# A grouped convolution on sixteen 32x32 tiles from resident x, and attention projections of q and k without halves

## The edit

In attention the halves of x and w go: q and k are projected from `xn` and `w` in float32, each product in two halves of 64 output channels; ScalarE writes x once instead of twice, GpSimd's subtraction goes, and so do the transfers into `x_rows`. The grouped convolution subtracts the mean from x in place on GpSimd, and TensorE reads x directly: sixteen products per tap, one for each of four quarters of channels and four tiles of 384 tokens, each with 32x32 weights, nine taps per group of 1,536 tokens, four banks. Taps at the border write only the columns and rows that exist. ScalarE evacuates a bank of 128x384 per quarter, and each goes to DRAM in one transfer. y in DRAM now has the order of x. The batch norm gives the mean back to x while it adds (GpSimd by a subtraction of its own, VectorE within its add), and holds two halves of y in place of three.

```diff
             def project_in(q, i):
-                pe.wait_ge(s["xn_hi"], q + 1)
-                pe.wait_ge(s["xn_lo"], q + 1)
+                pe.wait_ge(s["xn"], q + 1)
...
                 for m in (2, 3, 0, 1):
                     out = (ps_q, ps_k)[m // 2][:, m % 2 * QUAD:(m % 2 + 1) * QUAD]
-                    cols = slice(m * P, (m + 1) * P)
-                    last = split_product(nc, out, w_hi[:, cols], w_lo[:, cols], xn_hi[i][:, :],
-                                         xn_lo[i][:, :])
+                    for half in range(2):
+                        part = slice(P // 2 * half, P // 2 * (half + 1))
+                        last = nc.tensor.matmul(out[part, :], w[:, m * P + P // 2 * half:m * P + P // 2 * (half + 1)],
+                                                xn[i][:, :], start=True, stop=True)
...
-def conv1_stage(sh, w_dram, b_dram, x_rows, y_dram):
+def conv1_stage(sh, w_dram, b_dram, y_dram):
...
+            for g in range(groups):
+                for r in range(4):
+                    sp.wait_ge(s["y_kept"], 4 * g + r + 1)
+                    sp.dma_start(y_dram[quarter(r), g * C1_SPAN:(g + 1) * C1_SPAN].rearrange("j (c n) -> c j n", c=C1_T),
+                                 y[:, g % Y_RING, r, :]).then_inc(y_out[g % Y_RING], 16)
...
         @block.gpsimd
         def _(pool):
...
+            for g in range(groups):
+                b = g // C1_GROUPS
+                at = sh.x[:, g * C1_SPAN:(g + 1) * C1_SPAN]
+                nc.gpsimd.tensor_scalar(at, at, sh.gshift[:, b:b + 1], None, ALU.add).then_inc(s["centred"], 1)
...
+                for r in range(4):
+                    act.wait_ge(s["conv"], 4 * g + r + 1)
+                    nc.scalar.activation(y[:, g % Y_RING, r, :], sh.bank[4 * (g % 2) + r][:, 0:TILE], ACT.Identity,
+                                         scale=scale[:, r * B + b:r * B + b + 1], bias=bias[:, r:r + 1])\
+                        .then_inc(s["y_kept"], 1)
...
+            taps = [(0, 0)] + [(dy, dx) for dy in (0, -1, 1) for dx in (-1, 0, 1) if dy or dx]
+            for g in range(groups):
...
+                pe.wait_ge(s["centred"], g + 1 if at == C1_GROUPS - 1 else g + 2)
...
+                for n, (dy, dx) in enumerate(taps):
+                    c0, c1 = max(0, -dx), SIDE - max(0, dx)
+                    for r in range(4):
+                        for c in range(C1_T):
+                            top = C1_ROWS * at + TR * c
+                            r0, r1 = max(0, -dy - top), TR - max(0, top + TR + dy - SIDE)
+                            out = sh.bank[4 * (g % 2) + r][quarter(c), 0:TILE].rearrange("p (r c) -> p r c", c=SIDE)
+                            last = nc.tensor.matmul(
+                                out[:, r0:r1, c0:c1], w[quarter(r), dy + 1, dx + 1, :],
+                                image[quarter(r), top + r0 + dy:top + r1 + dy, c0 + dx:c1 + dx], start=n == 0,
+                                stop=n == len(taps) - 1, skip_group_check=True)
...
                 if by_pool(n):
+                    nc.gpsimd.tensor_scalar(x_of(n), x_of(n), minus_mean(n), None, ALU.subtract)\
+                        .then_inc(s["uncentred"], 1)
                     pool.wait_ge(s["relu"], n + 1)
-                    nc.gpsimd.tensor_tensor(rows_of(n), rows_of(n), y[:, n // FIT % 3, n % FIT, :, :], ALU.add)\
-                        .then_inc(s["by_pool"], 1)
+                    pool.wait_ge(s["uncentred"], n // 3 + 1)
+                    nc.gpsimd.tensor_tensor(x_of(n), x_of(n), y_of(n), ALU.add).then_inc(s["by_pool"], 1)
...
-                    nc.vector.tensor_tensor(rows_of(n), rows_of(n), y[:, n // FIT % 3, n % FIT, :, :], ALU.add)\
+                    nc.vector.scalar_tensor_tensor(x_of(n), y_of(n), minus_mean(n), x_of(n), ALU.subtract, ALU.add)\
                         .then_inc(s["by_dve"], 1)
```

More of the change, by code:

```diff
@@ L54, in constants @@
     out[:, C_GAVG:C_GAVG + P] = (c[:, None] // 4 == c[None] // 4) * 0.25
-    rows, own = np.arange(OUT_P), np.arange(2 * P - CB)
-    out[:OUT_P, C_SAME:C_SAME + OUT_P] = (rows[:, None] % CB == rows[None] % CB) / np.float32(FIT)
-    out[:OUT_P, C_OWN:C_END] = (rows[:, None] % CB == own[None] - (P - CB)) / np.float32(FIT)
+    own = np.arange(2 * P - QUARTER)
+    out[:, C_SAME:C_SAME + P] = (c[:, None] % QUARTER == c[None] % QUARTER) / np.float32(4)
+    out[:, C_OWN:C_END] = (c[:, None] % QUARTER == own[None] - (P - QUARTER)) / np.float32(4)
     return out
@@ L378, in step @@
                 spread(n + 2, j % 2)
[L379 to L383, removed]
             all_steps(sp, prologue, step, lambda row: None)
-            sp.wait_ge(s["gathered"], 16 * ROW_COPIES * (B - 1))
             sp.wait_ge(kbd_in[0], 128 * (last_step // 2))
@@ L455, in normalise_x @@
                 wait(act, s["v"], q - 1)
[L456 to L459, removed]
+                nc.scalar.activation(xn[i][:, :], sh.x[:, bass.ds(col, QUAD)], ACT.Identity,
+                                     scale=sh.gscale[:, bass.ds(image, 1)],
+                                     bias=sh.gshift[:, bass.ds(image, 1)]).then_inc(s["xn"], 1)
             def keep_v(q, k):
@@ L748, in conv1_stage @@
-def conv1_stage(sh, w_dram, b_dram, x_rows, y_dram):
+C1_T = 4
+C1_ROWS = C1_T * TR
+C1_SPAN = C1_T * TILE
+C1_GROUPS = IMG // C1_SPAN
+QUARTER = P // 4
+Y_RING = 3
+def conv1_stage(sh, w_dram, b_dram, y_dram):
     nc, B = sh.nc, sh.images
-    units = B * BLOCKS_C
-    halves, tiles = 2 * units, 4 * units
-    w_cols = BLOCKS_C * 3 * OUT_P
+    groups = B * C1_GROUPS
     with ExitStack() as ctx:
[L756 to L767, removed]
-        s = {n: sh.sem(f"c1_{n}") for n in (
[L769 to L778, removed]
@@ new lines, in conv1_stage @@
+        w = sh.sb(ctx, "c1_w", [P, 3, 3, QUARTER])
+        bias = sh.sb(ctx, "c1_bias", [P, 4])
+        scale = sh.sb(ctx, "c1_scale", [P, 4 * B])
+        pick = sh.sb(ctx, "c1_pick", [P, 4, 4, QUARTER])
+        y = sh.sb(ctx, "c1_y", [P, Y_RING, 4, TILE])
+        scale_ps = sh.bank[7][:, 0:4 * B]
+        s = {n: sh.sem(f"c1_{n}") for n in (
+            "w_in", "b_in", "picked", "spread", "tables", "centred", "conv", "y_kept", "counted")}
+        y_out = [sh.sem(f"c1_y_out{i}") for i in range(Y_RING)]
@@ L780, in conv1_stage, with quarter @@
+        def quarter(i):
+            return slice(QUARTER * i, QUARTER * (i + 1))
         block = ctx.enter_context(nc.Block())
@@ L783, in _ @@
         def _(sp):
-            sp.dma_start(w, w_dram).then_inc(s["w_in"], 16)
+            sp.dma_start(w[:, :, :, :].rearrange("p a b m -> p (a b m)"), w_dram).then_inc(s["w_in"], 16)
             sp.dma_start(bias[:, :], b_dram).then_inc(s["b_in"], 16)
[L787 to L809, removed]
@@ L810, in _ @@
-            for i in range(2):
-                sp.wait_ge(y_out[i], 16 * (units // 2))
+            for g in range(groups):
[3 more added lines that the diff above has]
+                                 y[:, g % Y_RING, r, :]).then_inc(y_out[g % Y_RING], 16)
+            for i in range(Y_RING):
+                sp.wait_ge(y_out[i], 64 * ((groups - i + Y_RING - 1) // Y_RING))
@@ L813, in _ @@
         @block.gpsimd
         def _(pool):
[L815 to L819, removed]
-                pool.wait_ge(x_in[u % 2], 16 * (u // 2 + 1))
-                for n, (r, g) in enumerate(((0, 0), (SPAN - 1, GROUPS - 1))):
-                    part = slice(CB * ROW_AT.index(r), CB * (ROW_AT.index(r) + 1))
-                    wait(pool, s["padded"], 2 * u + n)
-                    nc.gpsimd.tensor_copy(raw[part, u % 2, g, :], mean[part, column(u)].broadcast_to([CB, SIDE]))\
-                        .then_inc(s["padded"], 1)
+            for g in range(groups):
+                b = g // C1_GROUPS
+                at = sh.x[:, g * C1_SPAN:(g + 1) * C1_SPAN]
+                nc.gpsimd.tensor_scalar(at, at, sh.gshift[:, b:b + 1], None, ALU.add).then_inc(s["centred"], 1)
@@ L827, in _ @@
         @block.scalar
         def _(act):
-            act.wait_ge(s["w_in"], 16)
-            for cb in range(BLOCKS_C):
-                nc.scalar.activation(w_hi[:, cb], w[:, cb], ACT.Copy).then_inc(s["w_hi"], 1)
-            act.wait_ge(s["zeroed"], 1)
             act.wait_ge(s["tables"], 1)
             act.wait_ge(s["b_in"], 16)
-            def hi(h):
-                if h >= halves:
-                    return
-                u = h // 2
-                if h % 2 == 0:
-                    act.wait_ge(x_in[u % 2], 16 * (u // 2 + 1))
-                    act.wait_ge(s["padded"], 2 * (u + 1))
-                wait(act, s["conv"], 2 * (h - C1_RING + 1))
-                nc.scalar.activation(ring_hi[:, h % C1_RING, :, 1:1 + SIDE],
-                                     raw[:, u % 2, h % 2 * HALF:(h % 2 + 1) * HALF, :], ACT.Identity,
-                                     bias=minus[:, column(u)]).then_inc(s["hi"], 1)
@@ L848, in keep_y @@
-            def keep_y(t):
-                u, g = t // 4, t % 4 * 4
```

(188 more changed lines are left out.)

64 lines of the change are left out of this document (14 added, 50 removed).

## The computation

```python
x = x + attention(gn(x))      # q, k, v: 128x128 products; windows of 64 tokens, 8 heads; softmax; projection
x = x + grouped(gn(x))
x = x + stack2(gn(x))
x = x + stack3(gn(x))

def grouped(x, w, b, gamma, beta):            # 32 groups of 4 channels, 3x3 taps
    y = conv_general_dilated(x, w, (1, 1), 'SAME', feature_group_count=32) + b
    mean, var = jnp.mean(y, axis=(0, 1, 2)), jnp.var(y, axis=(0, 1, 2))
    return relu((y - mean) * rsqrt(var + 1e-05) * gamma + beta)
```

## Baseline

| what | before |
|---|---|
| median time of 3 runs | 2578.72 us |
| profiled execution, its own time | 2577.2 us |
| its span | 2575.3 us |
| TensorE matmul busy | 2034.6 us (79%) |
| VectorE busy | 1765.8 us (69%) |
| ScalarE busy | 1322.1 us (51%) |
| GpSimd busy | 1072.2 us (42%) |
| bytes moved by the dynamic queue | 262.17 MB |

### One profiled run, no edit

One profiled execution on the slowest core, in us unless ns is written; L12 is line 12 of the kernel. 1 busy time (PEld: TensorE's weight loads), 2 busy tenths in 40 slices (PEclk: granted clock), 3 DMA queues, 4 the chain that ended last, 5 costly groups with the idle time before them and its releaser, 6 DMA issues. The chain is left out here.

```text
span 2575.3 us, 63837 instructions
## 1 busy us (share of the span) xinstructions
PE 2034.6 (79%) x24134; PEld 1222.4 (47%) x24134; DVE 1765.8 (69%) x3549; ACT 1322.1 (51%) x2849; POOL 1072.2 (42%) x1400
## 2 busy tenths in 40 slices
PE   5588878887888888866788106999998389999996
PEld 4466656655665566545677102444443133333332
DVE  5588888888888888943455794666676445665653
ACT  6577767766776777633455432444443034333330
POOL 0488878887888888820000222222220031111100
PEclk8799999999999999967899557999999689999997
DMA  8200002200320032035444772244443323444434
GB/s 250 67 22 22 22 20 69 72 22 20 81 59 22 21 81 60 20 91 169 171 174 174 303 312 102 63 139 143 135 133 116 106 79 100 127 116 122 134 90 108
DMA packets 316088, 266.18 MB, mean 103 GB/s; under 512 B 198800, under 2 KB 291600, under 8 KB 314640
## 3 DMA queue, kind: packets, MB, share of 16 engines
q1 hardware_dynamic: 315792, 262.17, 32.7%
HBM read 104.48 MB, written 100.66 MB: 80 GB/s over the span
## 5 line engine op out<-in xcount | busy, mean ns | idle before, releaser
L1300 POOL TENSOR_SCALAR l_x<-l_x,l_scale,l_shift 128x384 f32<-128x384 f32 x192 | 156.3, 814 | 599.7 <-PE banks L1527 599.7
L436 POOL TENSOR_TENSOR at_prob<-at_prob,at_inv 128x512 f32<-128x512 f32 x288 | 294.5, 1044 | 107.5 <-DVE at_inv L581 105.0
L505 ACT ACTIVATE at_prob<-at_prob 128x512 f32<-128x512 f32 x288 | 182.0, 632 | 270.3 <-DVE at_prob L571 270.3
L1490 PE MATMUL banks<-l_a,l_taps 128*32 128x384 f32 x3456 | 310.6, 490 | 8.4 <-ACT l_r L1350 8.4
L1505 PE MATMUL banks<-l_above,l_taps 128*32 128x384 f32 x1728 | 307.0, 488 | 3.5 <-ACT l_above L1364 1.8
L1505 PE MATMUL banks<-l_below,l_taps 128*32 128x384 f32 x1728 | 305.7, 488 | 0.0
L1360 ACT ACTIVATE l_above<-l_below 96x384 f32<-96x384 f32 x144 | 75.5, 525 | 416.4 <-DVE l_below L1433 416.4
L1433 DVE SCALAR_TENSOR_TENSOR l_below<-banks,l_b,l_old 128x384 f32<-128x384 f32 x144 | 88.9, 618 | 218.4 <-PE banks L1505 188.5
L1419 DVE COPY l_old<-l_a 32x384 f32<-32x384 f32 x576 | 208.5, 362 | 26.1 <-ACT l_a L1337 14.9
L415 POOL TENSOR_TENSOR at_turn<-at_turn,at_tables 128x256 f32<-128x256 f32 x292 | 219.5, 774 | 1.0 <-ACT at_turn L476 1.0
L568 DVE TENSOR_REDUCE at_top<-banks 128x8 f32<-128x512 f32 x240 | 163.7, 682 | 74.0 <-PE banks L652 73.4
(11 more groups left out here) (163 smaller groups left out, 4747.4 us busy)
## 6 DMA issues: line engine op xcount, KB each, us to landing
l_x<-x_mid SPq DMA_DIRECT2D x48, 768.0 KB, 4.1
l_rows<-l_r SPq DMA_DIRECT2D x768, 48.0 KB, 2.0
c_raw<-x_rows SPq DMA_DIRECT2D x32, 768.0 KB
at_k_bd<-at_k SPq DMA_DIRECT2D x1168, 16.0 KB, 1.8
load_raw<-in_x SPq DMA_DIRECT2D x36, 512.0 KB, 4.5
x_rows<-x_res SPq DMA_DIRECT2D x24, 768.0 KB, 4.7
y<-c_y SPq DMA_DIRECT2D x32, 576.0 KB
bn_y<-y SPq DMA_DIRECT2D x8, 2304.0 KB, 13.8
```

The source lines that it names most:

```text
L436: nc.gpsimd.tensor_tensor(prob[i][p][:, :, :], prob[i][p][:, :, :], inv[i][p][:, :].unsqueeze(2).broadcast_to([P, HEADS, WIN]), ALU.mult). ...
L505: nc.scalar.activation(prob[j % 2][p][:, :, :], prob[j % 2][p][:, :, :], ACT.Exp).then_inc(s["exped"], 1)
L1490: last = nc.tensor.matmul(grid(acc(k)[block_rows(c), :]), e[:, dy + 1, dx, :], a[:, k % A_RING, rows_, dx:dx + SIDE], start=(dy, dx) == TA ...
```

## Expected

Transfers bounded the grouped convolution before, TensorE after the change. 2578.7 - 153 (convolution) - 4 (batch norm) - 5 (attention) = 2417 us, rounded to 2415 us, range 2375 to 2475 us.

## On the chip

Faster: a run takes 3.7% less time than it did.

With the change the kernel takes 2482.53 us (median of 4 runs, 2477.88 to 2485.16) against 2578.71 us of the kernel before: the ratio is 0.9628, with a 95% interval of 0.9604 to 0.9653. The profiled execution took 2484.1 us, its span is 2482.3 us.

A forecast was written before the change was run, and what follows sets the result against it.

The forecast's parts named there:

- the forecast's 5.76 us: Grouped convolution: nine taps of 0.64 us for one group of 1,536 tokens; 24 groups make 138 us.
- If sixteen tiles overlap like four, a tap takes 0.64 us: Grouped convolution on TensorE: sixteen 32x32 tiles overlap as four 128*32 tiles do, eight records of 384 columns in 0.64 us.
- the transfers that go: Grouped convolution: transfers bound its 302 us; without the gather and its loads TensorE is left, 149 us, 153 us less.
- The centring of two groups before the first product: Head of the grouped convolution: GpSimd centres two groups first, eight times 0.814 us, 6.5 us.
- the clock's rise and the last evacuation: Grouped convolution: 4 us added for both, within its forecast 149 us.
- its two effects: Attention: full precision lengthens the projection's key half, GpSimd loses an operation before k's copies; nearly cancelling, 5 us less.
- The batch norm was to gain 4 us: Batch norm: fewer small products at its head, one more subtraction on GpSimd; 4 us less.
- The way to the slower side: Grouped convolution: only four tiles run at once, about 2830 us, or eight, 2555 us; slower by over 0.2% had chance 0.05.

## Afterwards

### Why the forecast had the direction and missed the size

The main cause of the gain: the grouped convolution without gather, loads and halves takes 216.5 us in place of 302.4 us, 86 of the 93 us by which the profiled spans differ. With the old projections of the attention put back and the new convolution kept, the kernel took 2495.69 us, 0.965 of the kernel before, against 0.963 with the whole change. Which of gather, loads and halves weighs most no run separates.

The main cause of the miss lies in the same stage: the products took 205 us, where the forecast had 138 us; one tap, sixteen products for a group of 1,536 tokens, took 0.95 us (8.52 / 9) and not 0.64 us. What sets that pace is the supply of instructions: TensorE gets 256 of them per 3.78 us there, the new products need 13,824, and 54 blocks of 3.78 us are 204 us. The supply is not the whole distance to the forecast. In a loop, where no instructions had to be brought, a group still took 7.37 us: of the 2.76 us per group above the forecast's 5.76 us, the stops for instructions make 1.15 us, and 1.61 us stay without them, with a cause that is open.

**"If sixteen tiles overlap like four, a tap takes 0.64 us": they do overlap, but the term, 138 us for 24 groups, was too small.** A product in float32 runs as two records, here called its passes. Straight after a stop, the first passes of sixteen products started between 1202.533 and 1202.642, and their second passes between 1202.851 and 1202.985, 0.32 us later: all sixteen tiles run at once. But most products of the next tap start only from 1203.393 on, 0.86 us behind the first ones; over the stage a tap without a stop (no pause over 0.26 us between two starts) takes 0.84 us in the median. The granted clock is 1.00 of full speed from 1180 to 1280 us, so the clock is not the reason. The forecast priced the columns alone. A row of four tiles finished eight records in 0.64 us, sixteen instructions with the weight loads; sixteen tiles need 64 in the same 0.64 us, four times the rate, and nothing in that row says that they can be had. The supply brings 256 per 3.78 us, 43 per 0.64 us. With half the columns in every product the stretch from the first product to the last evacuation fell only from 207.2 to 199.4 us; with each product cut in two, the same columns in all, it rose to 405.3 us. In this stage, in straight code, the time goes with the instructions.

**What the stop is.** A packet of instructions is asked for, lands 1.07 us later, TensorE goes on 1.40 us after the landing, and 1.31 us after that the next is asked for. In all six runs with straight code the three took 1.07 to 1.16, 1.36 to 1.40 and 1.20 to 1.31 us, read where a stop of 0.3 us or more follows a packet; that is so for nearly all packets, but with the quarter of channels changing at every product for only 30 of 53. With the stores left out a packet still took 1.08 us, so the stores are not what makes it late. With the same products in a loop no packet came after the first round, the stops went, and a group took 7.37 in place of 8.52 us. The Trainium skill, page "Runtime: NRT & Kernel Launch", section "Instruction fetch mechanics", has instructions refilled in blocks of 16 KiB, 256 instructions, and calls the cost of crossing a block "mostly hidden". The trace agrees on the block (54 packets, 0.88 MB) and differs on the cost: in this stage it is not hidden.

**What would have been left.** Without stops a group still took 7.37 us, not 5.76 us. Products times their 0.32 us give 12.5 busy tiles on average (288 x 0.32 / 7.37), with the stops 10.8 (288 x 0.32 / 8.52). The Trainium skill, page "TensorE: Matmul & The Clock Gate", section "Measured speedup vs the span model", gives 10.6x for a packing of sixteen tiles; the 10.8 here is near that figure, the 12.5 above it, and neither is the full sixteen. What holds the last 1.6 us per group is open. It is spread over the taps: in the loop most starts follow each other after 17 ns or less, and in every tap there is a pause of 0.10 to 0.27 us between two starts. It is no fixed time per instruction: with half the columns in straight code a tap without a stop takes 0.55 us in the median, and not 0.84 us. With the quarter of channels changing at every product the stretch stayed at 207.2 us and a tap without a stop at 0.84 us, so nothing shows that this order would help. And the stores of y came next: in the loop they let a group pass every 7.85 us, so that the stores of 24 groups take 188 us whatever TensorE does. Three groups fit between evacuation and store, so the evacuations ended earlier, after 183.9 us, and the batch norm then waited for the stores; TensorE also started 9 us later in that run, and the kernel took 2482.24 us, as with the change. The forecast counted the transfers that go, and put no price on the store that stays.

**The other terms.** The centring of two groups before the first product was put at 6.5 us from an operation of 384 columns; from its start to the first product it measured 8.7 us (1115.87 to 1124.54). For the clock's rise and the last evacuation 4 us were counted; the last evacuation ended 1.7 us behind the last product (1329.99 to 1331.71). Attention was forecast 5 us shorter since its two effects seemed to cancel. The stage became 13.8 us shorter in the two profiles; the same code takes 1016 to 1029 us from run to run, and with the halves put back it took 1039.4 us. So the removed operations seem to weigh more than the longer full-precision products, by more than I counted; it is one profile with the halves put back, and the ratios of the two kernels to the one before, 0.9628 (0.9604 to 0.9653) and 0.965 (0.9618 to 0.9682), do not settle it. The batch norm was to gain 4 us and lost 0.9 us in the two profiles.

**The way to the slower side** was that fewer tiles run at once, four giving 2830 us and eight 2555 us. With 10.8 on average the kernel landed between the forecast and that. What held it was the supply of instructions and not a smaller number of tiles that can run at once: sixteen do.

### What to carry to other kernels

Price a row of products by its instructions as well as by its columns: here straight code passes 256 weight loads and products per 3.7 to 3.8 us, with 384 columns in a product or with half of them. Code that loops took the stops away; longer streams in each tile were not tried. A stop whose releaser is "issue", and which returns after the same number of instructions, is read beside the line of the instruction queue. When a stage is freed of its limit, the next one must be priced too; here it was the stores, 7.85 us per group, 0.7 us under the 8.52 us that were reached; in the loop, with 7.37 us per group, they held the last four groups and then the batch norm.

### What the runs showed of the hardware that was not expected

- The refill of instructions has a period of its own per 256: 3.67 us with half the columns, 3.74 us with twice the instructions, 3.78 us with the change, 3.73 us without stores.
- A loop of 1,152 loads and products over two groups, run twelve times, took its packets in the first round alone; a backward jump did not bring them again.
- Stores of 192 KB from 128 partitions in pieces of 1.5 KB let a group of four pass per 7.85 us, 100 GB/s, while the transfer engines were 27% busy. What holds them is open.
- The same attention took 1016 to 1029 us in six runs, so a difference of some 10 us in that stage needs more than one pair of profiles.
